# A four-layer network with a selective scan on one core: one projection for delta's low part, B and C, first products in front of the flag, last chunk closed on VectorE

## The chip, the core and the metric

The kernel runs on one core of a Trainium2 chip. A core has TensorE (PE in the profile; its weight loads are shown apart as PEld), VectorE (DVE), ScalarE (ACT), GpSimd (POOL) and SyncE (SP), which here issues every transfer. The metric is the device time of one execution in microseconds (us); the lower, the better.

## The reference, cut

The input x has 2048 rows of 128. Four layers follow one another, each as `x = x + layernorm(layer(layernorm(x)))`: causal attention with 16 heads of 8, a squared-ReLU layer with ternary weights, a selective scan (Mamba), and a linear layer with a bias. The change touches the scan layer and the last one:

```python
xc = silu(conv(x_path) + conv_b)               # 256 channels
x_dbl = einsum('bld,ed->ble', xc, W_x)         # 96 columns
dt_low = x_dbl[..., :64]; Bmat = x_dbl[..., 64:80]; Cmat = x_dbl[..., 80:]
dt = einsum('blr,dr->bld', dt_low, W_dt) + b_dt
delta = minimum(softplus(dt) + 0.0001, 10.0)
deltaA = minimum(exp(delta * A), 10.0)
deltaB_u = clip(delta * Bmat * xc, -10.0, 10.0)
h = clip(deltaA[t] * h + deltaB_u[t], -20.0, 20.0)   # step by step, 16 states per channel
y = clip(einsum('bldn,bln->bld', hs, Cmat) + xc * D_param, -50.0, 50.0)
out = einsum('bld,ed->ble', y * silu(z_path), W_out)
# last layer: x @ W.T + b + x @ (up_aux @ lora_up @ lora_down @ down_aux).T
```

## The kernel before, in words

The rows are cut into 4 chunks of 512 columns (`CHUNKS`, `CW`), each of 4 tiles of 128 (`TPC`). The program of each engine is written out by hand as one queue, executed in order; semaphores join the queues. The stages are: preparation of the weights (to 61 us), attention (to about 530), the rounds (to about 642), the scan (to about 905), and the tail of the last chunk.

**Rounds.** There are 7 (`ROUNDS`). In round k TensorE does, in this order: `up` of chunk k (the squared-ReLU layer's first matmul), `spread_bmax` of chunk k-3, `down` of chunk k-1, then for chunk k-2 `mamba_transpose`, `in_projection` (L848, L855) and `x_projection`. `x_projection` (L863 to L888) holds, for one chunk: delta's low part (L867, 64 columns), B spread over all partitions through the widened weight `wbT` (L872), delta's expansion (L877, which needs ScalarE's copy `dtl`), 16 narrow matmuls that give B with the rows on the partitions (L882), and C through `wcT` (L887, into the bank from which B was copied). ScalarE copies delta's low part, B (`b_rep`) and C (`c_rep`), and does the softplus as Exp (L1251) and Ln (L1256). VectorE adds the bias (`take_dt`, L1513), takes the largest |B| (`largest_b`), clamps delta and multiplies it with xc (`take_delta`, giving `dxc`), and scans a bound of the states (`bound_input`, `bound_scan`, L1531 to L1547). The copies of xT that `up` and `in_projection` need are in ScalarE's queue behind the Ln of the chunk before (L1018).

**Flag.** When the last chunk's bound is there, VectorE compares it with 19.99, a one-column matmul (L916) sums the answer over the partitions, and VectorE loads it into a register (L1575, L1577). If it holds, the scan needs no clip in its steps and runs as `plain_scan`; else `clipped_scan` runs.

**Scan.** 64 pairs of state groups (`Q`), 16 to a chunk (`PAIRS`). For each pair TensorE spreads delta and dxc over the 8 x 16 states of a group (L929), ScalarE does the Exp in place (L1264), VectorE multiplies with B (`scan_input`, L1587) and scans twice (L1642), GpSimd clips the product (L537) and weighs the states with C (`weigh_states`, L556), and TensorE sums the 16 states (L954). All of this began behind the flag. Chunk c-1's norms, out-projection and last layer (`out_projection`, `last_transpose`, `last_linear`) are interleaved with the scan of chunk c.

**Tail.** For the last chunk nothing is left to interleave: sum, clip and gate (L1605, L1608, L1613), out-projection (L966), squares (L1023) and the factor of the norm on ScalarE, scaled copies on ScalarE (L1049), the add on VectorE (`last_add`, L1618), norm, transpose, `last_linear` (L977 and, for the bias, L979, four times in turn), the same squares, scaled copies (L1072) and add, then the store.

## Time and profile before

| what | us |
|---|---|
| three executions | 928.39, 928.58, 934.68 |
| their median | 928.58 |
| the profiled execution | 933.36 |
| its span, first to last instruction | 931.7 |

Over the span TensorE is busy for 743.7 us (80%), VectorE 718.5 (77%), ScalarE 529.9 (57%) and GpSimd 338.8 (36%). These shares are means over stages with different limits, so each stage has to be read by itself: by a view of busy time in stretches, by the chain of work that ended last (followed back from the last instruction, in order of time), and by the timeline of one engine. TensorE's granted clock is given as a share of 2.4 GHz.

### The profile page before, as it was taken

To read this page: it belongs to the slowest core of one execution; us is meant where nothing else is said; L and a number is where in the kernel's file an instruction comes from. 1 tells how busy PE (TensorE), PEld (TensorE's weight loads), DVE (VectorE), ACT (ScalarE), POOL (GpSimd) and SP (SyncE) were. 2 spreads that over 40 slices of the span, in tenths; PEclk is the share of its full clock that TensorE was granted. 3 is DMA by queue.
4 is the path that set the end of the run, shared out by engine and by line. 5 is a ranking of instruction groups with operands and counts; after the bars stand their busy time and mean duration, and the time that the engine had idled before them with its cause. 6 is when DMAs were issued, how large, how long until landed. Compare 5 with 4: busy or idle time off the path is not lost.

```text
span 931.7 us, 16188 instructions
## 1 busy us (share of the span) xinstructions
PE 743.7 (80%) x6000; PEld 289.5 (31%) x6000; DVE 718.5 (77%) x1036; ACT 529.9 (57%) x1206; POOL 338.8 (36%) x330
## 2 busy tenths in 40 slices
PE   2768788899999999999989899994575786677663
PEld 1444333332333233332323545541111221222212
DVE  7777787988888998999840535656999999999970
ACT  2523556766777878888987445552333553553534
POOL 9201221112001102101001401001988998988880
PEclk9855789988998999999988999996667766776755
DMA  4340313002000000000000000000000000000000
GB/s 113 90 114 3 69 32 74 3 2 29 9 2 1 2 2 2 3 2 2 2 2 1 1 0 1 1 0 0 1 1 1 1 11 1 1 11 1 1 12 12
DMA packets 19603, 14.34 MB, mean 15 GB/s; under 512 B 3855, under 2 KB 19396, under 8 KB 19524
## 3 DMA queue, kind: packets, MB, share of 16 engines
q1 hardware_dynamic: 19524, 13.31, 6.2%
q8 instruction: 47, 0.77, 0.4%
q14 instruction: 32, 0.26, 0.1%
HBM read 8.91 MB, written 4.19 MB: 14 GB/s over the span
## 4 chain that ended last, share of the span: by engine, by line
PE 43%; DVE 34%; issue 8%; ACT 7%; POOL 6%; DMA 0%; POOLq 0%; SPq 0%; DVEq 0%; ACTq 0%
DVE maxcol L1420 19%; PE bank L749 10%; PE bank L731 5%; DVE arena_v L1642 5%; PE bank L929 5%; PE bank L712 4%; PE bank L848 3%; DVE arena_v L1587 2%; POOL arena_v L556 2%; PE bank L954 2%; POOL arena_v L537 2%; DVE xn L1313 2%; ACT probs L1184 2%; PE bank L827 2%; PE bank L718 1%
## 5 line engine op out<-in xcount | busy, mean ns | idle before, releaser
L1420 DVE TENSOR_REDUCE maxcol<-bank 128x2 f32<-128x1024 f32 (+3 forms) x320 | 323.2, 1060 | 52.3 <-PE bank L718 29.0
L1184 ACT ACTIVATE probs<-bank 128x512 f32<-128x512 f32 (+3 forms) x640 | 300.1, 535 | 90.1 <-PE bank L731 84.0
L522 POOL TENSOR_SCALAR_AFFINE_SELECT probs<-probs 128x256 f32<-128x256 f32 x128 | 52.3, 408 | 413.0 <-ACT probs L1184 412.9
L749 PE MATMUL bank<-probs,arena_v 128*32 128x256 f32 (+3 forms) x2560 | 192.5, 380 | 0.5 <-POOL probs L522 0.5
L929 PE MATMUL bank<-arena_k,sel 32*128 32x512 f32 x512 | 111.9, 930 | 78.2 <-DVE arena_v L1587 77.7
L1642 DVE TENSOR_TENSOR_SCAN arena_v<-bank,carry,arena_v 128x512 f32<-128x512 f32 x128 | 156.8, 1266 | 4.5 <-POOL arena_v L537 4.5
L1264 ACT ACTIVATE bank<-bank,neg_ag 128x512 f32<-128x512 f32 x128 | 79.4, 659 | 138.9 <-PE bank L929 138.9
L556 POOL TENSOR_TENSOR arena_v<-arena_v,c_rep 128x1024 f32<-128x1024 f32 x64 | 150.5, 2352 | 18.1 <-DVE arena_v L1642 14.2
L712 PE MATMUL bank<-arena_k,arena_q 48*128 48x512 bf16 (+3 forms) x640 | 125.0, 374 | 17.8 <-DVE maxcol L1420 14.5
L731 PE MATMUL bank<-arena_q,arena_k 51*128 51x512 bf16 (+3 forms) x640 | 133.2, 369 | 7.0 <-ACT probs L1184 7.0
L537 POOL TENSOR_SCALAR arena_v<-arena_v 128x1024 f32<-128x1024 f32 x64 | 67.0, 1047 | 89.5 <-DVE arena_v L1587 84.3
L1587 DVE TENSOR_TENSOR arena_v<-bank,parts 128x1024 f32<-128x1024 f32 x64 | 78.4, 1225 | 11.2 <-PE bank L929 5.1
L749 PEld LDWEIGHTS bank<-probs,arena_v 128*32 128x32 f32 x2560 | 54.3, 112 | 90.0 <-issue 59.1
L929 PEld LDWEIGHTS bank<-arena_k,sel 32*128 32x128 f32 x512 | 31.0, 263 | 151.7 <-issue 145.4
L731 PEld LDWEIGHTS bank<-arena_q,arena_k 51*128 51x128 bf16 x640 | 37.7, 94 | 120.4 <-ACT probs L1184 94.0
L954 PE MATMUL bank<-arena_v,gather 128*32 128x512 f32 x256 | 55.9, 963 | 4.6 <-POOL arena_v L556 4.6
L712 PEld LDWEIGHTS bank<-arena_k,arena_q 48*128 48x128 bf16 x640 | 32.3, 97 | 41.0 <-DVE maxcol L1420 35.7
L718 PE MATMUL bank<-mask_qk,ident_b 64*128 64x128 bf16 x256 | 33.1, 243 | 0.0
L718 PE MATMUL bank<-mask_s,ident_s 64*128 64x128 bf16 x256 | 32.8, 241 | 0.0
L582 PE MATMUL bank<-ident,xn 128*128 128x128 f32 x48 | 10.8, 367 | 27.3 <-DVE xn L1313 20.4
L531 POOL TENSOR_TENSOR probs<-probs 128x512 f32<-128x512 f32 x16 | 16.3, 1041 | 43.2 <-ACT probs L1207 43.2
L848 PE MATMUL bank<-xT,tapT 128*128 128x512 f32 x64 | 28.5, 598 | 2.9 <-ACT xT L1018 2.9
(225 smaller groups left out, 737.6 us busy)
## 6 DMA issues: line engine op xcount, KB each, us to landing
split_parts<-parts SPq DMA_DIRECT2D x8, 384.0 KB, 3.6
arena_q<-split_parts SPq DMA_DIRECT2D x48, 64.0 KB
arena_k<-split_parts SPq DMA_DIRECT2D x48, 64.0 KB
x<-in_L_attn_x SPq DMA_DIRECT2D x4, 256.0 KB, 3.0
arena_q<-maxT SPq DMA_DIRECT2D x64, 3.0 KB
out_x<-x SPq DMA_DIRECT2D x4, 256.0 KB, 2.3
probs<-in_L_ffn_w_fc SPq DMA_DIRECT2D x1, 256.0 KB
probs<-in_L_ffn_w_proj SPq DMA_DIRECT2D x1, 256.0 KB
```

The lines of the kernel that those rows point to most:

```text
L537: nc.gpsimd.tensor_scalar(b, b, 10.0, -10.0, ALU.min, ALU.max).then_inc(clip_done, 1)
L556: nc.gpsimd.tensor_tensor(hc_ring[q % NHC], h_ring[q % NH], c_of_t, ALU.mult).then_inc(hc_done, 1)
L712: ins = mm(b[:, par, 0:w], qs[r:r + ROWS, c % 2, 2 * quad + m, P * i:P * (i + 1)], ks[r:r + ROWS, 2 * quad + m, CW * g:CW * g + w], start= ...
L718: ins = mm(b[:, par, w - P:w], one[r:r + HALF, :], cut[r:r + HALF, :], start=False, stop=(one is ident_s))
L731: mm(st_bank[g % 3][:, q0:CW], ks[r:r + ROWS + 3, 2 * quad + m, P * j:P * (j + 1)], qs[r:r + ROWS + 3, c % 2, 2 * quad + m, q0:CW], start= ...
L749: ins = mm(pv_ps[32 * n:32 * n + 32, lo:hi], vaug[:, j, 4 * quad + n, :], probs[:, s % 3, n, lo:hi], start=(j == 0 and part == 0), stop=(j ...
L929: return mm(dst, sel[rows, sub, :], src[rows, hf, CW * c:CW * (c + 1)], start=True, stop=True, tile_position=(32 * blk, 0))
L1184: f(probs[:, s_ % 3, n, q0:CW], st_bank[(4 * s_ + n) % 3][:, q0:CW], ACT.Exp, scale=DK ** -0.5).then_inc(exp_done, 1)
L1264: f(decay_bank(m), decay_bank(m), ACT.Exp, scale=neg_ag[:, g:g + 1]).then_inc(decay_done, 1)
L1420: v.tensor_reduce(maxcol[:, w_ % 2, i, 2 * m:2 * m + 2, g], job_banks("piece", gp)[:, :, 0:w], AX.X, ALU.max).then_inc(scores_max, 1)
L1587: v.tensor_tensor(bu_ring[q % NB], dxc_ps, b_of_t, ALU.mult).then_inc(bu_done, 1)
L1642: v.tensor_tensor_scan(h_ring[m // 2 % NH][:, m % 2, :], decay_bank(m), bu_ring[m // 2 % NB][:, m % 2, :], start_of(m), ALU.mult, ALU.add) ...
```

## The change

In one sentence for each part:

- Delta's low part, B and C come from one matmul pass of 96 columns; ScalarE copies all 96 rows into `dtl`. `wbT` and `wcT` and their copies in the preparation go, as do L872, L887 and the two copies of ScalarE.
- SP stores rows 64 to 95 of `dtl` into DRAM and loads them back twice, each time repeated for 8 groups of 16 partitions, into `b_rep` and `c_rep`. The scan waits for these loads once in a chunk.
- B with the rows on the partitions comes from 4 transposes of `dtl` in place of 16 matmuls.
- The spread of dxc and delta of pair 0 moves into the last round, ahead of `spread_bmax`; the product of pair 0 stands on VectorE between `bound_input` and `bound_scan`, that of pair 1 in front of the flag.
- In `bound_scan` the two halves of the minimum, of the carry copy and of the maximum become one instruction each.
- `last_linear` adds the bias first, as one matmul with 512 columns.
- For the last chunk VectorE weighs the last states, and does the scaled adds in one fused operation per tile from PSUM; GpSimd adds the means of x back beforehand.

```diff
-        dtl = flat[0:DTR, S + 4 * CW:S + 8 * CW].bitcast(F32).rearrange("p (a t) -> p a t", a=2)
+        dtl = flat[0:96, S + 4 * CW:S + 8 * CW].bitcast(F32).rearrange("p (a t) -> p a t", a=2)
...
+            for c in range(CHUNKS):
+                t = slice(CW * c, CW * (c + 1))
+                sp.wait_ge(dtl_done, c + 1)
+                sp.dma_start(bc_rows[:, t], dtl[DTR:96, c % 2, :]).then_inc(bc_kept, 16)
+                sp.wait_ge(bc_kept, 16 * (c + 1))
+                for k, dst in enumerate((b_rep, c_rep)):
+                    rows = bc_rows[NST * k:NST * (k + 1), t].rearrange("(a n) t -> a n t", a=1)
+                    sp.dma_start(dst[:, t], rows.to_broadcast([CPG, NST, CW])).then_inc(bc_in[c], 16)
...
-                weigh_states(q)
+                if q + 1 < Q:
+                    weigh_states(q)
...
+            pool.wait_ge(xn_done[3], CHUNKS)
+            for i in range(S // P - TPC, S // P):
+                ins = nc.gpsimd.tensor_scalar(x[:, i, :], x[:, i, :], moments[:, i, 0:1], None, ALU.add)
+            ins.then_inc(x_uncentred, 1)
...
                 for hf in range(HALVES):
-                    ins = mm(bank[6][0:DTR, :], wxT[:, hf, 0:DTR], xc[:, hf, CW * c:CW * (c + 1)],
+                    ins = mm(bank[6][0:96, :], wxT[:, hf, :], xc[:, hf, CW * c:CW * (c + 1)],
...
-                pe.wait_ge(silu_done, 4 * c + 4)
-                for hf in range(HALVES):
-                    ins = mm(bank[7], wbT[:, hf, :], xc[:, hf, CW * c:CW * (c + 1)],
-                             start=(hf == 0), stop=(hf == HALVES - 1))
-                ins.then_inc(bc_ps, 1)
...
                 for i in range(TPC):
-                    for hf in range(HALVES):
-                        t1 = CW * c + P * i
-                        ins = mm(bank[6][:, NST * i:NST * (i + 1)], xc[:, hf, t1:t1 + P], wxT[:, hf, DTR:DTR + NST],
-                                 start=(i == 0 and hf == 0), stop=(hf == HALVES - 1), skip_group_check=True)
+                    ins = tr(bank[6][:, NST * i:NST * (i + 1)], dtl[DTR:DTR + NST, c % 2, P * i:P * (i + 1)],
+                             ident[DTR:DTR + NST, DTR:DTR + NST])
                 ins.then_inc(bt_ps, 1)
-                pe.wait_ge(bc_taken, 2 * c + 1)
-                for hf in range(HALVES):
-                    ins = mm(bank[7], wcT[:, hf, :], xc[:, hf, CW * c:CW * (c + 1)],
-                             start=(hf == 0), stop=(hf == HALVES - 1))
-                ins.then_inc(bc_ps, 1)
...
+            def scan_banks_free():
+
+                pe.wait_ge(consts, 23)
+                pe.wait_ge(relu_done, HT * CHUNKS)
+                pe.wait_ge(xT_done[2], CHUNKS)
+                pe.wait_ge(x2_done, CHUNKS)
+                pe.wait_ge(sp_a_done, 2 * CHUNKS)
+                pe.wait_ge(dxc_done, 2)
...
+                mm(tail_ps, ones[0:1, :], b_l[:, :].rearrange("p (a e) -> p a e", a=1).to_broadcast([1, TPC, D]),
+                   start=True, stop=True)
                 for i in range(TPC):
-                    mm(tail_ps[:, P * i:P * (i + 1)], xTc[c][:, P * i:P * (i + 1)], wlT[:, :],
-                       start=(i == 0), stop=False, skip_group_check=True)
-                    ins = mm(tail_ps[:, P * i:P * (i + 1)], ones[0:1, :], b_l[0:1, :],
-                             start=False, stop=(i == TPC - 1), skip_group_check=True)
+                    ins = mm(tail_ps[:, P * i:P * (i + 1)], xTc[c][:, P * i:P * (i + 1)], wlT[:, :],
+                             start=False, stop=True, skip_group_check=True)
...
+                if k == ROUNDS - 1:
+                    scan_banks_free()
+                    spread_dxc(0)
+                    spread_delta(0)
                 if in_round(k, 3):
                     spread_bmax(k - 3)
...
+            spread_dxc(1)
+            pe.wait_ge(over_done, 1)
+            mm(tail_ps[0:1, 0:1], over[:, :], ones[:, 0:1], start=True, stop=True).then_inc(over_ps, 1)
+
+            pe.wait_ge(flag_done, 1)
+            pe.wait_ge(bnd_b_done, 2 * CHUNKS)
...
-                    f(dtl[:, c % 2, :], bank[6][0:DTR, :], ACT.Copy).then_inc(dtl_done, 1)
-                    act.wait_ge(bc_ps, 2 * c + 1)
-                    f(b_rep[:, t], bank[7], ACT.Copy).then_inc(bc_taken, 1)
+                        act.wait_ge(bt_ps, c - 1)
+                        act.wait_ge(bc_kept, 16 * (c - 1))
+                    f(dtl[:, c % 2, :], bank[6][0:96, :], ACT.Copy).then_inc(dtl_done, 1)
...
-                    act.wait_ge(bc_ps, 2 * c + 2)
-                    f(c_rep[:, t], bank[7], ACT.Copy).then_inc(bc_taken, 1)
...
+            def scan_input(q):
+
+                c = q // PAIRS
+                if q % PAIRS == 0:
+                    dve.wait_ge(bc_in[c], 32)
...
+                dve.wait_ge(bnd_abs, 2 * c + HALVES)
+                chained(v.tensor_scalar(bnd_h[:, :, :], bnd_h[:, :, :], 10.0, None, ALU.min))
...
+                v.tensor_copy(bnd_c[:, :], bnd_b[:, :, CW - 1])
+                v.tensor_reduce(bnd_m[:, c:c + 1], bnd_b[:, :, :], AX.XY, ALU.max).then_inc(bnd_done, 1)
...
+                if k == ROUNDS - 1:
+                    scan_input(0)
                 if in_round(k, 3):
                     bound_scan(k - 3)
...
+            v.memset(carry[:, :], 0.0).then_inc(carry_set, 1)
+            dve.wait_ge(carry_set, 1)
+            scan_input(1)
             dve.wait_ge(over_ps, 1)
...
+            def last_add(k, done):
+                for i in range(TPC):
+                    n = TILES * k + S // P - TPC + i
+                    xs = x[:, S // P - TPC + i, :]
+                    ins = v.scalar_tensor_tensor(xs, tail_ps[:, P * i:P * (i + 1)], rstd[:, n:n + 1], xs,
+                                                 ALU.mult, ALU.add)
+                ins.then_inc(done, 1)
...
+                last_weigh()
                 finish_y(CHUNKS - 1, 1)
                 last_gate()
-                last_add(2 * CHUNKS - 1, x3_done)
-                last_add(2 * CHUNKS, x4_done)
+                dve.wait_ge(rstd_of[5], CHUNKS)
+                last_add(5, x3_done)
+                dve.wait_ge(rstd_of[7], CHUNKS)
+                dve.wait_ge(x_uncentred, 1)
+                last_add(7, x4_done)
```

## Rows read from the trace of the kernel before

**Rows 1.** Stretches: length, busy PE, PEld, DVE, ACT, POOL, PE clock, DMA, GB/s.

```profile
554.00:557.00 3.00, 2.69 (x7) 1.15 (x5) 0.20 (x2) 1.13 (x3) 0.00 (x0) 0.50 0.00 0
558.00:584.00 26.00, 25.27 (x101) 13.88 (x102) 13.22 (x39) 13.51 (x23) 4.04 (x4) 1.00 0.00 1
652.00:700.00 48.00, 31.24 (x148) 7.24 (x152) 46.60 (x41) 17.11 (x39) 43.22 (x26) 0.64 0.00 1
...
919.00:925.00 6.00, 5.79 (x16) 3.92 (x16) 0.00 (x0) 0.17 (x1) 0.00 (x0) 0.50 0.00 0
```

**Rows 2.** Chain that ended last, chunk 0: start, length, engine, tile, line.

```profile
549.23 1.91 PE bank L877 x4
...
553.03 2.82 PE bank L887 x4
...
558.05 3.80 PE bank L827 x8
```

**Rows 3.** The same chain for the chunks 1 to 3.

```profile
580.08 1.91 PE bank L877 x4
...
586.80 1.45 PE bank L895 x8
...
605.59 1.91 PE bank L877 x4
...
613.41 7.14 PE bank L848 x16
...
626.04 1.91 PE bank L877 x4
...
632.18 1.15 ACT arena_v L1256 x2
```

**Rows 4.** ScalarE's timeline, chunk 0: start, length, line, tiles, idle before.

```profile
547.40 0.59 ACT L1246 ACTIVATE parts<-bank 64x512 f32<-64x512 f32 x1
...
551.97 0.63 ACT L1251 ACTIVATE arena_v<-arena_v 128x512 f32<-128x512 f32 x1 [0.23 <-DVE arena_v L1513]
...
556.37 1.14 ACT L1256 ACTIVATE arena_v<-arena_v 128x512 f32<-128x512 f32 x2
```

**Rows 5.** VectorE's timeline, from the rounds to the first scan.

```profile
570.09 1.13 DVE L1338 SCALAR_TENSOR_TENSOR x<-bank,rstd,x 128x128 f32<-128x128 f32 x4 [2.44 <-ACT rstd L1014]
...
584.17 0.87 DVE L1506 TENSOR_SCALAR arena_v<-ident,bmax 128x128 f32<-128x128 f32 x4
...
634.90 1.28 DVE L1531 TENSOR_TENSOR arena_v<-arena_k,bank 128x512 f32<-128x512 f32 x2
...
636.87 0.43 DVE L1539 TENSOR_SCALAR arena_v<-arena_v 128x512 f32<-128x512 f32 x1 [0.17 <-ACT arena_v L1228]
...
642.71 0.09 DVE L1620 MEMSET carry<- 128x32 f32 x1 [0.67 <-DVE over_i L1575]
644.42 1.22 DVE L1587 TENSOR_TENSOR arena_v<-bank,parts 128x1024 f32<-128x1024 f32 x1 [1.62 <-PE bank L929]
...
649.07 2.45 DVE L1642 TENSOR_TENSOR_SCAN arena_v<-bank,carry,arena_v 128x512 f32<-128x512 f32 x2
```

**Rows 6.** The tail: three pieces of the chain, then timelines of ScalarE and VectorE.

```profile
902.59 2.39 POOLq L55
...
912.03 1.15 ACT nrm L1049 x4
...
918.94 0.79 PE bank L977 x2
...
926.57 1.51 ACT L1072 ACTIVATE nrm<-bank,moments,rstd 128x128 f32<-128x128 f32 x4
928.11 0.69 DVE L1618 TENSOR_TENSOR x<-x,nrm 128x512 f32<-128x512 f32 x1 [14.21 <-ACT nrm L1072]
```

**Rows 7.** ScalarE's timeline in the preparation: one of the two copies.

```profile
33.23 0.40 ACT L1128 ACTIVATE wbT<-bank 128x256 f32<-128x256 f32 x1
```

**Rows 8.** Transfers by issue: tensors, queue, count, size of each, us to landing.

```profile
x<-in_L_attn_x SPq DMA_DIRECT2D x4, 256.0 KB, 3.0
```

More of the change, by code:

```diff
@@ L171, in build @@
         wxT = sb("wxT", [P, HALVES, 96])
-        wbT = sb("wbT", [P, HALVES, P])
-        wcT = sb("wcT", [P, HALVES, P])
         wdtT = sb("wdtT", [DTR, DI])
@@ L252, in build @@
         pre_ps, silu_done = sem("pre_ps"), sem("silu_done")
-        dtl_ps, dtl_done, bc_ps, bc_taken = sem("dtl_ps"), sem("dtl_done"), sem("bc_ps"), sem("bc_taken")
+        dtl_ps, dtl_done, bc_kept = sem("dtl_ps"), sem("dtl_done"), sem("bc_kept")
+        bc_in = [sem(f"bc_in{c}") for c in range(CHUNKS)]
         dt_ps, sp_a_done, sp_exp, sp_ln, delta_done, dxc_done = (sem(n) for n in ("dt_ps", "sp_a_done", "sp_exp", "sp_ln", "delta_done", "dxc_done"))
@@ L930, in spread, with spread_delta, spread_dxc @@
                           tile_position=(32 * blk, 0))
+            def spread_delta(q):
+                if q >= 2:
+                    pe.wait_ge(h_done, 2 * (q - 1))
+                for i in range(2):
+                    spread(decay_bank(2 * q + i), delta, 2 * q + i).then_inc(delta_ps, 1)
+            def spread_dxc(q):
+                if q:
+                    pe.wait_ge(bu_done, q)
+                for i in range(2):
+                    spread(dxc_ps[:, i, :], dxc, 2 * q + i).then_inc(dxc_in, 1)
             def spread_both(q):
@@ L937, in spread_both @@
                     pe.wait_ge(bu_done, q + 1)
-                for i in range(2):
-                    spread(decay_bank(2 * q + i), delta, 2 * q + i).then_inc(delta_ps, 1)
+                spread_delta(q)
                 if q + 1 < Q:
                     spread_dxc(q + 1)
-            def spread_dxc(q):
-                for i in range(2):
-                    spread(dxc_ps[:, i, :], dxc, 2 * q + i).then_inc(dxc_in, 1)
+            def scan_banks_free():
[5 more added lines that the diff above has]
+                pe.wait_ge(dxc_done, 2)
             def sum_states(q):
@@ L1044, in finish_on_act @@
                     square_rstd(5, c)
+                    if c == CHUNKS - 1:
+                        return
                     if c:
@@ L1125, in _ @@
             f(wxT[:, :, :], wx_ps[:, :, 0:96], ACT.Copy)
-            for k, w in enumerate((wbT, wcT)):
-                cols = wx_ps[:, :, DTR + NST * k:DTR + NST * (k + 1)].rearrange("p h (a n) -> p h a n", a=1)
-                f(w[:, :, :].rearrange("p h (a n) -> p h a n", n=NST), cols.to_broadcast([P, HALVES, CPG, NST]), ACT.Copy)
             took(f(wdtT[:, :], b3[0:DTR, 2 * P:4 * P], ACT.Copy))
@@ L1613, in last_gate, with last_weigh @@
                 v.tensor_tensor(now, y_b[:, 1, :], now, ALU.mult).then_inc(y_done, 1)
-            def last_add(n, done):
-                xs = x[:, TPC * (CHUNKS - 1):, :]
-                dve.wait_ge(nrm_done, n)
-                v.tensor_tensor(xs, xs, nrm[:, 0, :, :], ALU.add).then_inc(done, 1)
-            v.memset(carry[:, :], 0.0).then_inc(carry_set, 1)
-            dve.wait_ge(carry_set, 1)
+            def last_weigh():
+                q = Q - 1
+                dve.wait_ge(h_done, 2 * Q)
+                dve.wait_ge(hc_used, 2 * (q - NHC + 1))
+                c_of_t = c_rep[:, S - CW:].rearrange("p (a t) -> p a t", a=1).to_broadcast([P, 2, CW])
+                v.tensor_tensor(hc_ring[q % NHC], h_ring[q % NH], c_of_t, ALU.mult).then_inc(hc_done, 1)
+            def last_add(k, done):
[5 more added lines that the diff above has]
+                ins.then_inc(done, 1)
             def steps_of_scan(scan):
-                scan_input(0)
                 for q in range(Q):
                     c, i = divmod(q, PAIRS)
-                    if q + 1 < Q:
+                    if 2 <= q + 1 < Q:
                         scan_input(q + 1)
```

83 lines of the change are left out of this document (35 added, 48 removed).

## The prediction

> **What bounds the kernel now.** I read first the busy shares by window [rows 1]: they say which engine fills which stage. From 558 to 584 us, inside the rounds, TensorE is busy 25.27 of 26 us; from 652 to 700, inside the scan, VectorE is busy 46.60 of 48 and GpSimd 43.22. So TensorE sets the rounds, and the pair VectorE/GpSimd the scan. A matmul taken out of the rounds should pay; one taken out of the scan should not. Then I read the chain that ended last through the rounds [rows 2]. For chunk 0 it stays on TensorE through the projection of delta's low part, of B (L872), delta's expansion (L877, 1.91 us from 549.23), the 16 narrow matmuls for the bound (from 549.23 + 1.91 to 553.03: 1.89), and C (L887, 2.82); the next `up` starts at 558.05. The chunks 1 to 3 repeat this [rows 3]. Beside it I read ScalarE [rows 4], because it shows what is late next once those matmuls are gone: the copy of delta's low part (547.40 to 547.99), the second Exp of the softplus (551.97 to 552.60), its two Ln (1.14), held back to 556.37 by the copy of C. Then VectorE from the bound to the first scan [rows 5], and the tail [rows 6]. All of what follows is saved from the span.
>
> **Preparation.** Two copies of 0.40 us (wbT, wcT) go from ScalarE [rows 7]. They stand in line ahead of a copy of xT that the next stage waits for. Neighbours of this size overlap, so between 0.3 and 0.8; I take 0.5.
>
> **The rounds.** All times are those of before. (a) B no longer sits between delta's low part and delta's expansion. The expansion now waits for the ScalarE copy, which covered itself under B: it starts at 548.0 and not 549.23, 1.2 us earlier, and TensorE stands idle for 0.7. The low part and B and C are one pass of 96 columns in place of 64; the streamed length is the same 512, so I cost the wider output at nothing, and the copy of 96 partitions like that of 64. (b) The 16 narrow matmuls (1.89) become 4 transposes: at 1.89/16 each 0.5 at most, near nothing at least. They are hidden: the softplus input that VectorE takes first ends 2.7 after the expansion's start (551.97 - 549.23) [rows 2, 4], the transposes at most 2.4 after it. (c) C's matmul and copy go.
>
> What is late next is the softplus on ScalarE. Counted from the expansion's start, the second Exp ends at 3.4 (552.60 - 549.23), and the Ln pair at 3.4 + 1.2 = 4.6. Behind the Ln stands the copy of xT that `up` waits for: 0.54 from the Ln's end to `up` (558.05 - 557.51). Chunk 0: `up` starts at 548.0 + 4.6 + 0.55 = 553.15 in place of 558.05, **4.9 us**. Chunk 1: behind it stands the spread of the bound's maximum, which needs VectorE's largest |B| and diagonal after the 2.7 (the diagonal 0.87 at 584.17, the other, over 64 columns, an estimate of 0.3) [rows 5], so it starts 3.9 after the expansion, at 580.08 - 1.2 + 3.9 = 582.8; it took 1.45 there, and I give it 0.9 at the upper clock (8 passes of 128 columns, each a quarter of L877's 0.48), so it ends at 583.7 and not at 588.25, **4.6 us**. Chunk 2: the same spread at 605.59 - 1.2 + 3.9 = 608.3, its 0.9, then four transposes and a copy of xT, 1.1 together (the copy 0.55 as before `up`, each transpose again a quarter of 0.48), and the in-projection begins at 610.3 and not at 613.41, **3.1 us**.
>
> **The last chunk, the flag and the first scan.** Its expansion starts 1.2 early, at 624.84, and the Ln end at 629.45, where those of before ended at 633.33 (632.18 + 1.15): 3.9. In the last round TensorE first waits for `sp_a_done` and then spreads dxc and delta of the first pair; behind it in its queue stands the spread of the maximum, which VectorE's bound needs. The wait ends at 624.84 + 2.7 = 627.55; the eight passes share two row blocks, so as four passes in a row they take 4 x 0.48 = 1.9 (L877: four in 1.91), the maximum 0.9: 630.35, and VectorE asks for it at 634.90 - 3.9 = 631.0. Hidden by 0.6 us at the upper clock; at the lower, 1.9 + 0.9 more, that is 2.2 late. On VectorE the first product (1.22) now stands between the bound's input (ends 636.18 - 3.9 = 632.3) and its scan; ScalarE's Abs ends at 636.84 - 3.9 = 632.95, so the product covers that wait and adds 0.6. The joined minimum does the second half (0.43) after the Abs too: 0.3 more, since one fixed cost goes. The joined maximum saves 0.1. Then memset (0.09) and second product (1.23) stand in front of the flag: 1.3, from which I take nothing off for the flag's matmul that they cover. The flag is read at 642.04 - 3.9 + 0.8 + 1.3 = 640.2. Its load took 0.67 up to the memset of before; the branch lies between nothing and 1.62 (VectorE waited for TensorE then, row 644.42), and I take 0.7, nearer to the other number of this place. The first scan starts at 641.6 in place of 649.07: **7.5 us**, bounds 6.6 to 8.2. Nothing that came between (two products, two clips, two Exp, four spreads in turn) is left to wait for. From there each pair of scans keeps its pace, because VectorE had no gap there [rows 1].
>
> **Transfers.** B and C reach all partitions by one store and two loads for each chunk on SP's queue, behind the attention's rows and ahead of the output stores. Before shows no such transfer; the nearest is a load of the same 256 KB from DRAM, 3.0 us [rows 8], so I bound the three of a chunk between 3 x 3.0 and, with rows of 2 KB repeated, several times that. Chunk 0's have from 548 to 632, 84 us, chunk 3's from 625 until the scan's last quarter. Price nothing either way. If they were late, VectorE, and behind it every scan, would wait.
>
> **The scan's tail.** The last weighing leaves GpSimd, where it ran from 902.59 for 2.39 after another one [rows 6]; VectorE has ended its last scan by then and needs about 1.25 (0.69 for half the size): **1.1**. The scaled add of chunk 3: ScalarE's 1.15 and the add's 0.69 + 0.05 become four fused adds on VectorE, 1.13 [rows 5]: **0.75**. The end: 1.51 and 0.69 + 0.05 become 1.13: **1.1**. The means that GpSimd adds back run under the last linear layer. The last linear layer took eight pieces like the one at 918.94, two matmuls each in 0.72 to 0.79, 5.87 in all, with the clock at 0.50 [rows 1]: 0.36 a matmul. Now the bias is two passes of 512 columns, 2 x 0.96 at that clock (L877's 0.48 doubled), and eight matmuls between 0.24 (a quarter of L877's 0.48, doubled) and 0.36; I take 0.24, since the weights no longer alternate between 128 rows and one: 3.85, **2.0 us**, bounds 1.0 (at 0.36) and 3.8 (upper clock, half of 3.85). In the scan the same edit is worth nothing: GpSimd is continuously busy there.
>
> **Sum.** 0.5 + 4.9 + 4.6 + 3.1 + 7.5 + 1.1 + 0.75 + 2.0 + 1.1 = 25.55. The rows at 554 to 557 show TensorE at 0.50 of its clock, and C's projection took 2.82 there in place of 1.9. New gaps come, so I charge one such fall: 1.0. Saved 24.55. The profiled execution took 933.36 (1.66 around its span); it would be 908.8. The median shown is 928.58, 4.8 below that execution, in parts of the kernel that I can't see from one trace; I take the same saving: **904.0 us**.
>
> [...] At 554 to 557 the clock row reads 0.50 (1.2 GHz) after the narrow matmuls, and at 558 to 584 it reads 1.00 (2.4 GHz) over gaps of 0.7 us [rows 1]. [...]
>
> **Rivals.** (1) *The clock falls in the new gaps.* Gaps: chunk 0, 550.4 to 553.15 less four transposes; chunk 1 and 2, 1.5 us each. A fall of the 3 us seen at 554 to 557 costs 1.5 us of TensorE's work, three times 4.5, less the 1.0 charged; and 2.2 at the spread before the bound: +5.7, 909.7. For it: 554 to 557. Against: 25.27 of 26 at full clock. Chance 0.2. (2) *The products in front of the flag delay it.* If the branch costs its full 1.62 and the joined operations their full parts, +0.9 + 0.5; with the spread at the lower clock +2.2: 907.6. Chance 0.13. (3) *The rounds are not TensorE's.* If ScalarE's table loads or VectorE's statistics hold each round, only (a)'s 1.2 remains of chunks 0 to 2: 9.0 lost, 913.0. Against: TensorE's 25.27 of 26, which leave 0.7 for any such wait. Chance 0.07. (4) *Slower:* TensorE stays at 1.2 GHz through all rounds. Each us of matmul at full rate then takes one more; it decides from 24.55 us of such work. The in-projections alone are 4 x 7.14 = 28.6; with the rest of rows 1's density some 55: 959.0. Against: 1.00 over 26 us. Chance 0.02.
>
> **Chances.** The sum as it stands (901 to 907): 0.58. Rivals 0.2, 0.13, 0.07, 0.02. Its lower end is no fall (1.0), the branch at nothing (0.7), the last layer at the upper clock (1.8): 900.5, and I put 900; the upper end takes in rivals 1 and 2, the first with the branch's 0.9 on top: 910.6, and I put 911. A measurement of this kernel tells about 1% from no change; 1% is 919.3. Faster 0.96, same 0.02, slower 0.02.
>
> **What would show it.** The expansion 0.7 us after delta's low part; the Ln pair straight behind the Exp; `up` of the last chunk some 5 us after the expansion's start; the first scan about 3 us after the bound's last operation; VectorE continuous from there; the last linear layer near 3.85 us; clock 1.00 from 545 until the bound. Wrong if VectorE waits for a transfer, if the clock row shows 0.5 in the rounds, or if the first scan does not follow the flag.

## The result and the profile after

The changed kernel took 918.5 us (median of four executions, 913.0 to 921.4) beside 931.6 us for the kernel before on the same chip: a ratio of 0.985 with a 95% interval of 0.981 to 0.989. The profiled execution took 918.4 us with a span of 916.7, where that of before had 931.7. So the span fell by 15.0 us and not by the 24.55 of the forecast; the measured time lies 7.5 us above the upper end of the range. The sign was right, the size was not.

In both traces chunk 0's input projection starts at nearly the same moment (536.61 us before, 536.44 after), so the stages behind it can be set side by side directly. The chain that ended last in the changed kernel through the rounds, to be held against [rows 2, 3] (start, length, engine, tile, line, instructions):

```profile
536.44 7.14 PE bank L863 x16
...
547.88 2.00 PE bank L887 x4
...
552.89 6.63 PE bank L842 x8
559.52 0.89 PE bank L898 x8
...
576.55 2.00 PE bank L887 x4
...
579.49 0.89 DVE arena_v L1534 x4
...
580.42 2.07 PE bank L898 x8
582.49 5.37 PE bank L851 x32
...
604.29 2.08 PE bank L898 x8
606.37 0.87 PE bank L597 x4
607.25 0.61 ACT xT L1035
...
607.90 9.86 PE bank L863 x16
...
627.08 1.98 PE bank L898 x8
```

The steps come in the order forecast, and the waits that were to go are gone: delta's expansion (L887) starts 11.44 us after chunk 0's input projection in place of 12.62, and chunk 3's `up` (L842) at 16.45 in place of 21.44. But what follows takes too long. `up` lasts 6.63 us where [rows 2] has 3.80 for the same eight matmuls; `spread_bmax` (L898) 0.89 the first time and 2.07, 2.08, 1.98 from then on; chunk 3's input projection 9.86 us where [rows 3] has 7.14. The same stages by stretches (length, busy PE, PEld, DVE, ACT, POOL, PE clock, DMA share, GB/s):

```profile
546.00:552.00 6.00, 3.99 (x15) 1.57 (x13) 2.64 (x8) 3.76 (x6) 0.00 (x0) 1.00 0.14 38
552.00:558.00 6.00, 5.11 (x6) 2.11 (x7) 1.92 (x4) 2.03 (x4) 1.66 (x2) 0.50 0.19 60
558.00:579.00 21.00, 19.50 (x79) 10.62 (x77) 11.46 (x33) 10.88 (x19) 2.50 (x3) 0.98 0.02 4
579.00:586.00 7.00, 5.58 (x26) 5.58 (x27) 4.58 (x12) 1.87 (x4) 0.00 (x0) 0.52 0.24 76
586.00:603.00 17.00, 15.38 (x52) 7.33 (x51) 10.43 (x31) 9.82 (x17) 0.00 (x0) 1.00 0.02 4
603.00:613.00 10.00, 8.03 (x18) 4.71 (x19) 7.28 (x15) 5.87 (x10) 0.00 (x0) 0.51 0.17 53
...
642.00:690.00 48.00, 29.55 (x144) 6.96 (x144) 46.66 (x41) 16.39 (x36) 43.30 (x26) 0.68 0.00 1
```

The clock column names it: 0.50 to 0.52 (1.2 GHz) in three stretches, 0.98 to 1.00 between them. Finer stretches put them at 552.0 to 558.8, 579.4 to 586.1 and 603.2 to 613.3 us; a fourth, from 627.1 on, makes the last chunk's spread slow. The kernel before had two in its rounds and not only the one in [rows 1]: 553.7 to 557.1 in chunk 0 and 584.4 to 587.8 in chunk 1, which [rows 3] shows as a spread of 1.45 us and which has this row:

```profile
585.00:587.00 2.00, 2.00 (x5) 0.97 (x4) 0.04 (x1) 0.16 (x1) 0.00 (x0) 0.50 0.00 0
```

The DMA column shows a second thing that is new in the same stretches, the copies of B and C. The scan itself (642 to 690) is as dense on VectorE as in [rows 1].

What stands ahead of the first three low stretches on TensorE is new too: a wait of about 1.5 us or more, in which the clock fell. (Ahead of the fourth there are only waits of 0.81 and 0.70 us.) Its timeline, the chunks 0 to 2 (start, length, idle time before in brackets):

```profile
547.88 1.98 PE L887 MATMUL bank<-parts,wdtT 64*128 64x512 f32 x4 [0.80 <-ACT parts L1266]
549.79 0.42 PE L890 MATMUL bank<-ident,parts 16*128 16x16 f32 x4
550.14 0.66 PE L597 MATMUL bank<-ident,xn 128*128 128x128 f32 x4
552.89 6.63 PE L842 MATMUL bank<-xT,fcT 128*128 128x512 f32 x8 [2.09 <-ACT xT L1035]
...
580.42 2.07 PE L898 MATMUL bank<-arena_v,ones 128*128 128x128 f32 x8 [1.54 <-DVE arena_v L1534]
...
604.29 2.08 PE L898 MATMUL bank<-arena_v,ones 128*128 128x128 f32 x8 [1.53 <-DVE arena_v L1534]
```

VectorE at the end of the rounds, to be held against [rows 5]:

```profile
629.09 1.29 DVE L1559 TENSOR_TENSOR arena_v<-arena_k,bank 128x512 f32<-128x512 f32 x2 [0.88 <-PE bank L898]
630.29 1.22 DVE L1524 TENSOR_TENSOR arena_v<-bank,parts 128x1024 f32<-128x1024 f32 x1
631.42 0.68 DVE L1565 TENSOR_SCALAR arena_v<-arena_v 128x1024 f32<-128x1024 f32 x1
632.14 3.11 DVE L1568 TENSOR_TENSOR_SCAN arena_v<-arena_v,bnd_c 128x512 f32<-128x512 f32 x2
...
639.10 2.46 DVE L1673 TENSOR_TENSOR_SCAN arena_v<-bank,carry,arena_v 128x512 f32<-128x512 f32 x2 [0.79 <-DVE over_i L1605]
```

The first scan follows the flag by 0.79 us, sooner than the 0.67 + 0.7 of the forecast. Two small things stand ahead of it: 0.88 us of waiting for a spread at the lower clock, and a scan of the bound (L1568) that takes 3.11 us.

The tail, against [rows 6] (chain):

```profile
892.43 1.24 DVE arena_v L1641
...
900.72 1.14 DVE x L1647 x4
...
906.95 2.07 PE bank L970 x2
909.02 2.02 PE bank L973 x8
```

The weighing runs on VectorE straight behind the last scan, the adds are fused (1.14), the last layer takes 4.09. From the end of the last scan to the end of the span: 24.30 us in place of 29.15.

### The profile page after: what moved, and what is told of

Same layout as the page of the kernel before. It is cut to its first block, busy times and chain, and to the rows that moved or that the text cites. A ratio compares the mean times of both kernels' runs of the same rounds, so it can differ in the third digit from the quotient of the medians.

```text
span 916.7 us, 15979 instructions
## 1 busy us (share of the span) xinstructions
PE 708.0 (77%) x5896; PEld 274.8 (30%) x5896; DVE 720.3 (79%) x1031; ACT 522.0 (57%) x1188; POOL 338.7 (37%) x333
## 4 chain that ended last, share of the span: by engine, by line
PE 38%; DVE 36%; issue 9%; ACT 7%; POOL 6%; DMA 2%; SPq 1%; DVEq 0%; ACTq 0%
DVE maxcol L1437 21%; PE bank L764 9%; DVE arena_v L1673 7%; PE bank L746 5%; PE bank L727 4%; PE bank L863 3%; PE bank L907 3%; POOL arena_v L546 2%; DVE arena_v L1524 2%; POOL arena_v L565 2%; PE bank L842 2%; DVE xn L1330 2%; DMA split_parts<-parts 2%; ACT probs L1202 1%; PE bank L733 1%
## 5 line engine op out<-in xcount | busy, mean ns | idle before, releaser
L764 PE MATMUL bank<-probs,arena_v 128*32 128x256 f32 (+3 forms) x2560 | 189.9, 376 | 0.5 <-POOL probs L531 0.5
L907 PE MATMUL bank<-arena_k,sel 32*128 32x512 f32 x512 | 104.1, 867 | 91.7 <-DVE arena_v L1524 87.7
L565 POOL TENSOR_TENSOR arena_v<-arena_v,c_rep 128x1024 f32<-128x1024 f32 x63 | 148.1, 2351 | 18.7 <-DVE arena_v L1673 15.0
L907 PEld LDWEIGHTS bank<-arena_k,sel 32*128 32x128 f32 x512 | 29.1, 246 | 160.4 <-issue 154.7
L948 PE MATMUL bank<-arena_v,gather 128*32 128x512 f32 x256 | 53.2, 920 | 4.7 <-DVE arena_v L1641 2.9
L863 PE MATMUL bank<-xT,tapT 128*128 128x512 f32 x64 | 31.3, 645 | 2.7 <-ACT xT L1035 2.7
L1035 ACT ACTIVATE xT<-bank 128x512 f32<-128x512 f32 x16 | 9.5, 594 | 40.7 <-PE bank L597 40.7
```

The lines of the kernel that those rows point to most:

```text
L565: nc.gpsimd.tensor_tensor(hc_ring[q % NHC], h_ring[q % NH], c_of_t, ALU.mult).then_inc(hc_done, 1)
L764: ins = mm(pv_ps[32 * n:32 * n + 32, lo:hi], vaug[:, j, 4 * quad + n, :], probs[:, s % 3, n, lo:hi], start=(j == 0 and part == 0), stop=(j ...
L907: return mm(dst, sel[rows, sub, :], src[rows, hf, CW * c:CW * (c + 1)], start=True, stop=True, tile_position=(32 * blk, 0))
```

## The experiments

Theory 1: the new waits on TensorE let its clock fall. Theory 2: the copies of B and C, in the same stretches, slow TensorE. The measure that is free of how long the attention took is the time from the start of chunk 0's input projection to the start of the first scan (112.46 us before, 102.66 after). All of it in one table; "down" is the down projection beside chunk 1's spread (L851 of the changed kernel; e10 and e11 have it ahead of the spread), durations by the timeline, which can give a group a little more than the chain above:

| kernel | `up` of chunk 3 | down | input projection of chunk 3 | first scan at | whole, ratio to before |
|---|---|---|---|---|---|
| before | 3.80 | 3.74 | 7.14 | 112.46 | 1 |
| changed | 6.63 | 5.57 | 9.86 | 102.66 | 0.985 |
| changed, second time (after_again) | 5.74 | 5.37 | 9.95 | 100.72 | 0.9857 (0.9819 to 0.9894) |
| e4_late_loads | 6.62 | 5.57 | 9.86 | 103.57 | 923.7 us, one execution |
| e2_fill_small | 6.64 | 5.58 | 8.17 | 102.60 | 921.5 us, one execution |
| e8_fill_first | 3.80 | 3.74 | 9.56 | 96.37 | 909.8 us, one execution |
| e9_fill_one | 5.70 | 3.74 | 7.14 | 95.88 | 918.3 us, one execution |
| e3_fill_large | 3.80 | 3.74 | 7.14 | 93.80 | 914.9 us, one execution |
| e1_fill_all | 3.80 | 3.74 | 7.14 | 92.19 | 0.9726 (0.9695 to 0.9757) |
| e7_fill_clip | 3.80 | 3.74 | 7.14 | 91.55 | 0.9767 (0.9735 to 0.9798) |
| e11_reorder | 3.80 | 3.84 | 7.14 | 89.07 | 0.9694 (0.9644 to 0.9744) |
| e10_reorder_fill | 3.80 | 3.84 | 7.03 | 87.18 | 0.9649 (0.9607 to 0.9691) |

The single times of one execution are shown and not argued from, because the stages ahead of the rounds differ by several us from one execution to the next. Every row's durations and first scan come from one trace; the two traces of the changed kernel lie 1.94 us apart there, so smaller differences are read from the durations that make them up.

**The changed kernel once more (after_again).** No edit.

> The changed kernel as it is, timed beside the kernel before on the chip on which the parts of it below are timed, so that their times can be set against each other: 918.5 us and the ratio 0.985 of its first timing, within 0.4% either way.

Measured: 920.5 us, ratio 0.9857 (0.9819 to 0.9894). It is the yardstick for the others, and it shows how far two executions of one kernel differ in the rounds: 100.72 us to the first scan here, 102.66 in the first profile, with the same three places slow. But in chunk 0 the clock fell here ahead of the long wait and not in it: the transposes that stand before that wait were slow already, 1.09 us where the first profile has 0.66.

```profile
553.77 1.09 PE L597 MATMUL bank<-ident,xn 128*128 128x128 f32 x4
556.52 5.74 PE L842 MATMUL bank<-xT,fcT 128*128 128x512 f32 x8 [1.66 <-ACT xT L1035]
```

**All gaps filled (e1_fill_all).**

```diff
+            def keep_busy(n, c):
+                if c >= 0:
+                    pe.wait_ge(silu_done, 4 * c + 4)
+                for _ in range(n):
+                    mm(bank[7][:, 0:DI], ident[:, :], tapT[:, 0, :], start=True, stop=True)
...
                 ins.then_inc(dtl_ps, 1)
+                keep_busy(1, c)
...
                 ins.then_inc(bt_ps, 1)
+                keep_busy((3, 3, 3, 1)[c], c)
...
                     mamba_transpose(k - 2)
+                    keep_busy(1, k - 3)
                     in_projection(k - 2)
```

> The changed kernel with unused work for TensorE in the new gaps of the rounds, and nothing else changed: products of 256 fp32 columns whose result is read by nobody, estimated at 0.5 us each at the upper clock; one while the copy of the low part is awaited, three (one in the last chunk) while the diagonal of the sums is awaited, one behind the transposes ahead of the next chunk's input projection. The changed kernel's trace has the granted clock at 0.50 in four stretches of the rounds, and there: delta's product of chunk 0 (L842) 6.63 us, where before had 3.80, the down projection of chunk 1 (L851) 5.37 instead of 3.57, the input projection of chunk 3 (L863) 9.86 instead of 7.14, and the spreading of the sums 1.98 to 2.08 instead of 0.9. Theory 1 (the gaps let the clock fall): with the gaps filled all of these are back at the times of before, the first scan starts about 11 us earlier after chunk 0's input projection (102.7 us in the changed kernel, then about 92), and the whole takes about 907 us. Theory 2 (the copies of B and C to memory and back, which are under way in the same stretches, are what slows TensorE): the durations stay, the first scan starts at 103 to 105 us, and the whole takes 918 to 921 us. The result of the added products is not used.

Measured: every duration is back at that of before, the first scan at 92.19 us as expected; 910.8 us in all, where about 907 was expected. The stretches that had 0.50 to 0.52, in this kernel's trace (columns as above):

```profile
552.00:558.00 6.00, 5.25 (x22) 3.06 (x22) 3.85 (x11) 3.98 (x7) 1.03 (x2) 1.00 0.25 87
...
579.00:586.00 7.00, 6.70 (x51) 5.86 (x50) 5.29 (x18) 2.40 (x5) 0.00 (x0) 1.00 0.22 75
...
603.00:613.00 10.00, 9.75 (x24) 4.22 (x24) 5.90 (x8) 6.55 (x11) 0.00 (x0) 1.00 0.03 8
```

The clock is 1.00, while the transfers run at the same share and rate (0.25 and 0.22). The waits were not shortened, they were only filled; so 102.66 - 92.19 = 10.5 us was the price of the clock alone (8.5 by the second trace of the changed kernel). That is theory 1, and theory 2 is in trouble.

**Loads out of the rounds (e4_late_loads).**

```diff
+            sp.wait_ge(sp_a_done, 2 * CHUNKS)
+            for c in range(CHUNKS):
+                t = slice(CW * c, CW * (c + 1))
                 for k, dst in enumerate((b_rep, c_rep)):
```

> The changed kernel with the loads of B and C, eight transfers that spread each row over 8 groups of partitions, issued only when the rounds of projections are over; the stores, 32 rows of a chunk each, stay where they are. The gaps on TensorE stay. Theory 1: delta's product of chunk 0 still about 6.6 us, the down projection of chunk 1 about 5.4, the input projection of chunk 3 about 9.9, granted clock 0.50 there. Theory 2: with the transfers gone from the rounds these are 3.8, 3.6 and 7.1. The first scan itself says little here, since the products in front of the flag now wait for the late transfers, estimated at 3 us or more.

Measured: 6.62, 5.57 and 9.86, the numbers of the changed kernel to 0.01 us, with the transfers gone from these stretches:

```profile
555.00:561.00 6.00, 5.03 (x6) 2.10 (x7) 2.01 (x4) 2.11 (x4) 1.58 (x2) 0.51 0.00 0
582.00:589.00 7.00, 5.51 (x26) 5.51 (x27) 4.66 (x12) 1.94 (x4) 0.00 (x0) 0.53 0.01 2
606.00:616.00 10.00, 7.95 (x18) 4.71 (x19) 7.27 (x15) 5.95 (x10) 0.00 (x0) 0.51 0.00 1
```

Clock 0.51 to 0.53 at a DMA share of 0.00 to 0.01: theory 2 is refuted. (The late loads put 5.54 us of transfer on the chain of waits, yet VectorE waited only 0.82 us for them, where 3 us or more was estimated, and the first scan came 0.9 us later than in the changed kernel.)

**Which gaps (e2_fill_small, e3_fill_large, e8_fill_first, e9_fill_one).** The same `keep_busy`, with these calls alone:

```diff
e2: keep_busy(1, c) behind the low part, keep_busy(1, k - 3) ahead of in_projection
e3: keep_busy((3, 3, 3, 1)[c], c) ahead of up and spread_bmax
e8: keep_busy((3, 0, 0, 0)[c], c)
e9: keep_busy((1, 1, 1, 0)[c], c)
```

> As the first kernel of this set, but unused products only in the two short gaps: one behind the low part's product (gap of 0.70 to 0.81 us) and one ahead of the next input projection (0.69 us). The gaps of 1.53 us ahead of the spreading of the sums stay open. Theory 1 in the form that the gap ahead of the spreading counts: the falls of chunks 1, 2 and 3 stay (down projection of chunk 1 about 5.4 us, input projection of chunk 3 about 9.9, spreading about 2.0), and the first scan starts at 100 to 103 us. If it is the short gaps that count, the durations are back at 3.6, 7.1 and 0.9, and the scan starts at about 92 us. Theory 2: no change, 103 us or later. The result of the added products is not used.

> As the first kernel of this set, but unused products only in the gap ahead of the spreading of the sums (three, in the last chunk one). The gaps of 0.70 to 0.81 us behind the low part's product stay open. Theory 1 in the form that the gap of 1.53 us counts: the falls of chunks 1 to 3 go, down projection of chunk 1 3.6 us, input projection of chunk 3 7.1, first scan at about 94 us. If the short gaps alone bring the clock down: durations as in the changed kernel, 103 us. Theory 2: no change either. The result of the added products is not used.

With the short gaps filled nothing is gained on the whole (102.60; of the table's durations only chunk 3's input projection changed, 8.17 where about 9.9 was expected). With the long ones filled nearly all is gained (93.80, and e1's 92.19 with both). So most of the price hangs on the long gaps of this kernel. What e3 still lacks is in chunk 0: there a fall did come, behind a short gap of 0.81 us, and the three products of `keep_busy` (six passes) that take 1.56 us in e1 took 2.90.

> The changed kernel with three unused products of 256 columns in one gap only, that of chunk 0 ahead of the next chunk's first matmul of the squared-ReLU layer (L842); the other gaps stay open. If each gap sets off its own fall: L842 3.80 us in place of 6.63, and in the chunks 1 and 2 all as in the changed kernel (down projection 5.4 to 5.6, input projection of chunk 3 9.9, spreading 2.0), so that the first scan starts 102.7 - 2.8 = 99.9 us after chunk 0's input projection. If the later falls hang on the first: they go too, 94 us. The result of the added products is not used.

Neither of the two answers: 96.37 us, between 99.9 and 94. Chunk 0's fall is gone, chunk 2's stayed (9.56, behind a wait of 1.63 us), and in chunk 1, where nothing was filled either, there was a wait of the same 1.63 us with no fall behind it. TensorE's timeline there, and the stretch (columns as above):

```profile
573.83 1.13 PE L906 MATMUL bank<-arena_v,ones 128*128 128x128 f32 x8 [1.63 <-DVE arena_v L1542]
574.79 3.74 PE L851 MATMUL bank<-pjT,probs 128*128 128x128 f32 x32
```

```profile
572.00:579.00 7.00, 5.34 (x48) 5.03 (x46) 5.33 (x15) 2.18 (x4) 0.00 (x0) 1.00 0.23 78
...
596.00:602.00 6.00, 5.31 (x11) 2.60 (x11) 4.31 (x7) 4.14 (x6) 0.00 (x0) 0.50 0.11 33
```

> The changed kernel with one unused product of 256 columns instead of three ahead of each of the three gaps of 1.53 us and more, so that some 1 us of each stays open, a little more than the 0.70 us behind the low part's product. With three products the first scan came 93.8 us after chunk 0's input projection, with none 102.7 or, in another run, 100.7. If gaps up to about 1 us cost nothing: 93 to 94.5 us here as well. If it is the sum of the idle time that counts and not the length of one gap: about 98 us. The result of the added products is not used.

95.88 us, between the two numbers again, and for two reasons that the trace separates: the gaps of 0.91 us that were left in the chunks 1 and 2 had no fall behind them, while chunk 0 still had one (`up` 5.70; it began at 555.4, before the one added product was done), and the last chunk, not filled here, spread at the lower clock (2.08). So the length of one gap does not decide it alone: the clock fell in a gap of 1.54 us in the changed kernel, not in one of 1.63 us in e8, and behind one of 0.81 us in e3.

**The parts by themselves (e5_tail_alone, e6_old_projection).** e5 is the kernel before with `last_weigh`, the fused `last_add`, `x_uncentred` and the new `last_linear` of the diff. e6 is the changed kernel with the old `x_projection`, ScalarE's copies and `wbT`, `wcT`.

> The kernel before with the tail's part of the change alone: bias of the last layer as one matmul, last weighing on VectorE, last adds fused on VectorE, means added back by GpSimd. My sum for these four terms was 1.1 + 0.75 + 2.0 + 1.1 = 4.95 us; in the changed kernel's trace the time from the end of the last scan to the end of the span fell from 29.15 to 24.30. If they are independent of the rest: the same 24.3 here, everything before the last scan as in the kernel before, and 4.9 us less than before in all (ratio about 0.995). Rival: GpSimd's adding back of the means or the bias's pass of 512 columns costs something in the scan that the changed kernel's trace mixes with the gain elsewhere: less than 3 us.

Measured: 929.3 us beside 934.6, ratio 0.9941 (0.9919 to 0.9962); the first scan at 112.44 us, as in the kernel before; last scan to end 24.75 us, 0.45 above the changed kernel's, of which 0.38 is the out-projection (1.55 us for 1.17). It is independent of the rest.

> The changed kernel with the projections of before put back (delta's low part, B and C apart, ScalarE's copies of B and C, no transfer); the products in front of the flag and the tail stay changed. In my sum the products and joined operations were worth 7.5 - 3.9 = 3.6 us of the last chunk's 7.5. Theory 1 (what was lost was lost to the gaps that the new projection opens): no stretch of the rounds at the lower clock beyond those of before, first scan 112.5 - 3.6 = 109 us after chunk 0's input projection, and with the tail's 4.9 about 8.5 us less than before: ratio 0.991. Rival (the products in front of the flag delay it): the first scan at 111 us or later.

Measured: 925.4 us, ratio 0.9908 (0.9877 to 0.994), where 0.991 was expected. The first scan is at 105.63 us, 3.4 earlier than expected, and 2.66 of that come from before chunk 3's input projection, where TensorE has the same instructions in both. The reason is the clock again, this time in the kernel before: its two falls, in the chunks 0 and 1, are missing here, though ahead of `up` there is a wait of 1.77 us (columns as above, then the timeline)

```profile
554.00:557.00 3.00, 3.00 (x15) 1.76 (x14) 1.10 (x5) 0.72 (x2) 0.00 (x0) 1.00 0.00 0
558.00:584.00 26.00, 24.54 (x97) 13.16 (x97) 13.58 (x37) 14.06 (x25) 4.04 (x4) 1.00 0.00 1
```

```profile
558.77 3.80 PE L832 MATMUL bank<-xT,fcT 128*128 128x512 f32 x8 [1.77 <-ACT xT L1038]
```

From chunk 3's input projection on, the first scan comes 4.17 us earlier than before, against the 3.6 forecast for the products and joined operations. The rival (that they delay the flag) is refuted. That the whole still came out as forecast is luck: in this trace chunk 0's input projection started 1.71 us later than before (538.32 for 536.61), and that took back part of what the rounds had gained.

**The scan of the bound (e7_fill_clip).**

```diff
+            pool.wait_ge(over_done, 1)
             clip_input(0)
```

> The first kernel of this study (unused products in all the gaps), and GpSimd's first clip waits for the flag's sum, so that it no longer runs beside the scan of the bound. In the traces that scan took 3.11 us beside the clip, and 2.46 for the same shape in the scan stage. Theory (both read SBUF over the same port, and one holds the other up): 2.46 here, the first scan 0.65 us earlier after chunk 0's input projection (93.4 in the first kernel, then 92.7), and the whole some 0.6 us less than 910.8, within what the timing can tell. Rival (the bound's scan is slower by its operands, two tiles of SBUF where the other reads one from PSUM): 3.11 stays. The result of the added products is not used.

```profile
624.30 2.46 DVE L1579 TENSOR_TENSOR_SCAN arena_v<-arena_v,bnd_c 128x512 f32<-128x512 f32 x2
```

2.46 us and the first scan at 91.55 us: 0.64 earlier than e1's 92.19, as expected (the 93.4 of the expectation is not e1's number). GpSimd's clip took 1.40 us beside that scan in the changed kernel and takes 1.04 here. The operands are the same, so it was the neighbour; the kernel before, which has no clip beside this scan, took 2.46 too (L1542). The Trainium skill, "SBUF — State Buffer", section "Who interferes with whom", says that a VectorE instruction with two inputs in SBUF contends with a GpSimd instruction that reads SBUF; the trace agrees, 3.11 beside the clip and 2.46 without it. In the whole time the two kernels can't be told apart (0.9767 and 0.9726, with intervals that overlap).

**Useful work in the gaps (e10_reorder_fill, e11_reorder).** With e7's clip in both:

```diff
+                if k == 3:
+                    down(2)
                 if in_round(k, 0):
                     up(k)
...
-                if in_round(k, 3):
-                    spread_bmax(k - 3)
-                if in_round(k, 1):
+                if in_round(k, 1) and k != 3:
                     down(k - 1)
                 if in_round(k, 2):
                     mamba_transpose(k - 2)
+                if in_round(k, 3):
+                    spread_bmax(k - 3)
```

> The changed kernel with useful work in the gaps: the down projection of chunk 2 ahead of the squared-ReLU layer's first matmul of chunk 3, that of chunk 3 ahead of the spreading of chunk 1's sums, the transposes for the scan layer ahead of that spreading; in what stays open unused products (one behind each low part, two in chunk 2, one in chunk 3, one ahead of each input projection); GpSimd's first clip behind the flag's sum. From the trace with GpSimd's clip moved and unused products in all gaps (first scan 91.55 us after chunk 0's input projection): the gap ahead of L842 (2.0 us with its filling) and that ahead of chunk 1's spreading (1.6) go, and 0.5 in chunk 2: 87.5 us, and the whole 4 us below that kernel's 911.0, ratio to the kernel before about 0.973. Rival (what TensorE gains there ScalarE's softplus or VectorE's chain of chunk to chunk takes back): 91 us. The result of the added products is not used.

> The same new order and the moved clip, without any unused product. If it is the gaps of 1.5 us and more that let the clock fall: the falls of chunks 0 and 1 go with the order alone (L842 3.80 us, down projections 3.57), that of chunk 2 may stay (input projection of chunk 3 up to 9.9), and the first scan starts 88 to 92 us after chunk 0's input projection. If the falls come for the mean load and not for the long gaps: 95 us or more.

Measured: 87.18 us and 904.8 in all with the fillers (ratio 0.9649), 89.07 us and 909.0 without (0.9694). For e10 the first scan came as expected; the whole came out lower than the 0.973 expected, and the rounds do not account for that. For e11 the number falls in its range, but not all of the mechanism held. The falls of the chunks 1 and 2 went, chunk 0's did not: it moved to the down projection that now stands there, behind the short gap of 0.81 us, and `up` behind it is at 3.80 again; the last chunk's spread took 1.61 us, 1.16 in e1 (timeline, then the stretch):

```profile
554.02 5.46 PE L852 MATMUL bank<-pjT,probs 128*128 128x128 f32 x32
...
552.00:560.00 8.00, 7.92 (x44) 6.42 (x43) 4.57 (x11) 2.34 (x5) 0.00 (x0) 0.79 0.24 74
```

In e10, where the same down projection takes 3.84 us and the short gap is filled, no stretch of the rounds is below 1.00:

```profile
552.00:558.00 6.00, 5.76 (x43) 4.54 (x41) 4.56 (x11) 2.50 (x5) 0.00 (x0) 1.00 0.33 98
558.00:579.00 21.00, 20.05 (x67) 9.91 (x68) 12.40 (x37) 13.27 (x24) 4.04 (x4) 1.00 0.03 9
579.00:600.00 21.00, 20.45 (x90) 12.13 (x89) 16.26 (x47) 13.22 (x24) 0.00 (x0) 1.00 0.13 40
```

This kernel beats both of the case: 3.5% off the kernel before, where the change alone brought 1.5%.

## Why the prediction was wrong, step by step

**The step that failed** is the last one of the sum, "so I charge one such fall: 1.0", and behind it the price in rival 1, a fall "of the 3 us seen at 554 to 557". There were four falls and not one, and where the sum charged 1.0 us the clock cost 10.5: `up` of chunk 3 lost 2.83 us; the spread and the down projection of chunk 1 lost 1.2 + 1.8; the spread, the transposes and the input projection of chunk 2 lost 1.2 + 0.4 + 2.7; the last chunk's spread made VectorE wait 0.88. Added up that is 11.0 by durations, and 10.5 by the first scan of e1. The mechanism was on the list as rival 1 with a chance of 0.2, but its size was taken from the one fall in [rows 1], 3 us long and 1.5 us dear, so that even with every fall it ended at 909.7. In the changed kernel the clock stayed down for 6.8, 6.7 and 10.2 us in the chunks 0 to 2, and a fall cost 2.8 to 4.3 us there. It should have been priced from both sides, as the other unknowns were: one fall's length was known from a single row, and TensorE had not waited in the 17 us ahead of it.

The second fall of the kernel before was overlooked. The prediction saw its slow spread (1.45 us in [rows 3]) and set it to 0.9 "at the upper clock", so the 4.9 and the 4.6 book the end of both falls as gained. By e6 that is 1.0 us in chunk 0 and 1.7 in chunk 1, 2.7 us that the rounds of before give back by themselves when the two do not come. Both came behind the 16 narrow matmuls of 16 columns, 1.9 us of work, with no wait on TensorE in the 17 us ahead, so idle time is not needed for a fall; the chunks 2 and 3, and all four of e6, have the same matmuls and no fall.

I also held the 0.7 us gaps of [rows 1] at clock 1.00 against the rival. That was true of the kernel before. Filling them alone gains nothing on the whole (e2), but with the long gaps filled or closed and the short ones open, chunk 0 still has a fall behind one of 0.81 us (e3, e11), and with both filled it has none (e1, e7, e10). And the rows said nothing of waits of 1.5 us and more. The Trainium skill, "TensorE: Matmul & The Clock Gate", section "HAM oscillation — how this bites in real kernels", tells of a kernel whose bursts of matmuls are separated by waits of some 3 to 5 us and which starts again at the lower clock behind every one of them. The waits here are shorter: the chunks 0 to 2 of the changed kernel behave so all the same (0.50 to 0.52 behind 1.5 to 2.1 us), e8's 1.63 us and e6's 1.77 us do not (1.00).

**The other terms held.** Without the clock they come out as follows, up to the first scan in e1, for the tail in the changed kernel's trace:

| step | forecast | measured |
|---|---|---|
| chunk 0, `up` earlier | 4.9 | 4.99 (16.45 for 21.44) |
| chunks 0 and 1, input projection of chunk 2 earlier | 9.5 | 9.34 (47.00 for 56.34) |
| chunks 0 to 2, input projection of chunk 3 earlier | 12.6 | 12.20 (64.60 for 76.80) |
| to the first scan | 20.1 | 20.27 (92.19 for 112.46) |
| of it from chunk 3's input projection on | 7.5 | 8.07 (27.59 for 35.66), with 0.65 lost to the clip |
| last weighing | 1.1 | 1.16 (last scan to final sum 3.39 for 4.55) |
| scaled add of chunk 3 | 0.75 | 0.73 (4.12 for 4.85, gate to sum) |
| last layer and its neighbours | 2.0 | 1.86 (what remains of 4.85) |
| end | 1.1 | 1.10 (1.13 for 2.23) |

(In e1's own trace the tail takes 24.94 us for the changed kernel's 24.30: its out-projection ran at the lower clock, 1.89 us for 1.17.) The forecast's bound of 3.8 us for the last layer should read 3.9, 5.87 less half of 3.85; nothing hangs on it. The flag term came out above its forecast; its load and branch took 0.79 together where I had allowed 0.67 + 0.7. Added up, with the tail of the changed kernel: 20.27 + 4.85 + 0.17 that chunk 0's projection started earlier + 0.18 inside the scan = 25.47, beside the 25.55 of the sum; less the 10.47 of the clock, 15.0, the fall of the span. Of the 0.5 us for the preparation nothing can be said: over the kernels of this study chunk 0's input projection started between 532.6 and 543.0 us, whatever was changed behind it. The median of before was 931.6 beside the changed kernel and 928.6 in the times shown ahead, three executions of the same four. Of the 14.5 us between forecast and result 9.5 are the clock and 3 lie in that median; the other 2 are not accounted for, and are less than what executions of one kernel differ by.

**Rivals 2 and 3** are refuted as they stand: the products do not delay the flag (e6: 4.17 us earlier), and TensorE is what holds the rounds, since filling its waits changes nothing but the clock and shortens them by 10.5 us. One condition of rival 2 did occur, the spread at the lower clock; it made VectorE wait 0.88 us, not 2.2. **Rival 4** did not occur: between the falls the clock is 0.98 to 1.00. **The transfers** cost nothing, as forecast: TensorE's durations do not hang on them (e4), and VectorE waits for none of them in the changed kernel's trace.

**Open** is what makes the clock fall behind one gap and not behind another of the same length. Between the two executions of the changed kernel chunk 1's spread took 2.07 and 1.16 us, and e6 lacks the falls of before with the same instructions. What was shown is that with all gaps filled the rounds have no fall (e1, e7, e10), that with the long ones alone filled or closed most of them go (e3, e11), and that with them open falls come in most chunks.

## What to carry to other kernels

When an edit takes work out of the engine that sets the pace, list the waits that it opens there and price them twice: as idle time, and as a fall of the clock that outlasts the wait and slows the work behind it. Look first for work that is ready and can be moved into the wait (here the next down projection and the transposes); where there is none, products that nobody reads were worth 10 us here. And look for falls in the kernel before, whose end the sum would count as gained, and measure a fall by more than one row before using its length as a price.

## What the runs showed of the hardware that I had not expected

- A low stretch of 6.7 to 10.2 us began in a wait of 1.5 to 2.1 us on TensorE in the changed kernel: the loss (2.8 to 4.3 us) was larger than the wait.
- Idle time alone does not tell when: 1.63 us once with and once without a fall in the same execution (e8), 1.77 us without (e6), 0.81 us with one (e3, e11), and two falls of the kernel before with no wait in the 17 us ahead, behind 1.9 us of matmuls of 16 columns.
- VectorE's scan with both inputs in SBUF took 3.11 us beside GpSimd's clip and 2.46 without it, and the clip 1.40 instead of 1.04; both lost.
- Two loads of 256 KB per chunk, at 53 to 76 GB/s on the mean of the low stretches, changed none of the three TensorE durations of e4 by more than 0.01 us.
